# Relative-position bands: pads written once, narrower writes, and the halo's projections moved between two stages

### What is the reference?

```python
x = x + 0.5 * ffn(layernorm(x), gate_w, w1, w2, w3, sw1, sw2, sw3)
x = x + attn(layernorm(x), qkv_w, qkv_b, proj_w, proj_b, rel_emb)
x = x + 0.5 * ffn(layernorm(x), gate_w, w1, w2, w3, sw1, sw2, sw3)

def ffn(x):                      # 8 experts of width 352, the best 2 for each token; one shared, width 192
    y = sum(comb[:, e:e+1] * (silu(x @ w1[e]) * (x @ w3[e])) @ w2[e] for e in range(8))
    return y + (silu(x @ sw1) * (x @ sw3)) @ sw2

def attn(x):                     # b=4, n=512, 16 heads of 8
    qkv = (x @ qkv_w.T + qkv_b).reshape(b, n, 3, H, HD).transpose(2, 0, 3, 1, 4)
    q, k, v = qkv[0], qkv[1], qkv[2]
    logits = einsum('bhqd,bhkd->bhqk', q, k) / sqrt(8)
    # q is read a second time with batch and position regrouped; the logit of distance m is
    # q_pos . rel_emb[h, m] for |distance| < 100 and about -1e8 outside
    pos = _rel_pos_logits(q_pos, rel_emb).reshape(b, H, n, n)
    probs = softmax(logits + pos)
    return einsum('bhqk,bhkd->bhqd', probs, v) @ proj_w.T + proj_b
```

### What was edited?

The halo's projection, its two picks and its values (`v 0`) move from rounds of job 1 to the stretch between job 1 and the heads, where there are fewer warm-up transposes (3 and 3 in place of 12, 4 and 9). The afar picks and pieces come one round sooner. The second pick of `q` and the load of the exponential's table go behind the first four dots; halves of `halo` and `k` change the engine that copies them. `hi` and `lo` have three buffers in place of two. Job 0's shares turn into lines in round 10 in place of 5, and their two transfers go to SyncE's queue from ScalarE's. The pads of `rel_rows` are written once for each tile, ahead of all else; each write of four heads then carries 200 columns of 328 a head, a read waits for its own write and the pads, and all four writes of the first tile stand ahead of its reads.

```diff
@@ -79,8 +79,7 @@
 GATES_AT = [1, 16, 0]
 GATING_AT = [{1: (1,), 2: (2, 3, 4), 3: (5, 6)}, {17: (1, 2), 18: (3, 4), 19: (5, 6)}, {0: (1, 2, 3), 1: (4, 5, 6)}]
 SPREAD_AT = [(6,), (22,), (5,)]
-LINES_AT = [5, NU + 2, 5]
-LINES_OUT_AT, LINES_IN_AT = 6, 9
+LINES_AT = [10, NU + 2, 5]
 BY_LINES = [(1,), (1,), (1,)]
 
 
@@ -89,7 +88,7 @@
 PAD = P
 ROW = H * WIN
 CHUNK = 4 * WIN
-QUEUE = [(0, 0), (0, 1), (0, 2), (1, 0), (0, 3), (1, 1), (1, 2), (1, 3), (0, 4), (0, 5), (0, 6), (0, 7), (1, 4), (1, 5), (1, 6), (1, 7)]
+QUEUE = [(0, 0), (0, 1), (0, 2), (0, 3), (1, 0), (1, 1), (1, 2), (1, 3), (0, 4), (0, 5), (0, 6), (0, 7), (1, 4), (1, 5), (1, 6), (1, 7)]
 
 KEYS = [(max(0, qt * P - HALO), min(NK, (qt + 1) * P + HALO) - max(0, qt * P - HALO)) for qt in range(QT)]
 BAND_AT = [ROW * qt for qt in range(QT + 1)]
@@ -102,6 +101,7 @@
 FILLS = [sum((k0 > 0) + (k0 + count < KEY_TILES[qt] * P) for qt, (k0, count) in enumerate(KEYS[:n + 1])) for n in range(QT)]
 
 VW = 32
+HI_RING = 3
 
 SMALL_WIDTHS = (E, 2, 2, E * E, 4)
 SMALL_AT = [sum(SMALL_WIDTHS[:i]) for i in range(len(SMALL_WIDTHS) + 1)]
@@ -155,8 +155,6 @@
                     steps.append(("spread", k, SPREAD[4 * group + i - start]))
             if i == LINES_AT[k]:
                 steps.append(("lines", k))
-        if j == 0:
-            steps += [("lines_out",)] * (u == LINES_OUT_AT) + [("lines_in",)] * (u == LINES_IN_AT)
         for ahead in (5, 3, 1, 0):
             if 0 <= i - DOWN_LAG + ahead < len(jobs) * NU:
                 down_j, down_u = jobs[(i - DOWN_LAG + ahead) // NU], (i - DOWN_LAG + ahead) % NU
@@ -198,7 +196,7 @@
     for g in range(GROUPS + 2):
         if g < GROUPS:
             n = ROWS_OF_HEADS * g
-            steps += [("dot", n + i) for i in range(ROWS_OF_HEADS)]
+            steps += [("dot", n + i) for i in range(ROWS_OF_HEADS)] + [("pick", "q", 1), ("function", 1)] * (g == 0)
             steps += [("score", n), ("score", n + 1), ("low", n), ("low", n + 1), ("score", n + 2), ("score", n + 3), ("low", n + 2),
                       ("low", n + 3)]
             steps += {0: [("v", 1), ("warm", 8, COOL_BANK)], 1: [("fill", 1)], 2: [("xb",)]}.get(g, [])
@@ -242,9 +240,8 @@
     put((end - 1, ("drain", 0)), (end, ("back", 0)), *[(end, ("add", 0, t)) for t in AFAR + (HALO_TILE,)],
         *[(end, ("stat", 2, t)) for t in NORMS[2]], (end, ("variance", 2)), (end + 3, ("rsqrt", 2)),
         (end + 2, ("scale", 2)), (end + 4, ("turned", 0)), (end + 5, ("proj", "afar")),
-        (end + 7, ("pick", "afar", 0)), (end + 7, ("pick", "afar", 1)))
-    put(*[(end + 8 + m // 2, ("piece", m)) for m in range(PAIRS)])
-    put((end + 12, ("proj", "halo")), (end + 16, ("pick", "halo", 0)), (end + 17, ("pick", "halo", 1)), (end + 18, ("v", 0)))
+        (end + 6, ("pick", "afar", 0)), (end + 6, ("pick", "afar", 1)))
+    put(*[(end + 7 + m // 2, ("piece", m)) for m in range(PAIRS)])
     for i in range(2 * NU, 2 * NU + DOWN_LAG):
         rounds[i].append(("warm", 1, DOT_BANK, 2 * NU - 3))
     steps += sum(rounds, [])
@@ -253,8 +250,9 @@
     steps += [("piece", m) for m in range(PAIRS + 2, 2 * PAIRS)]
     for n, t in ((3, 0), (4, 1)):
         steps += [("add", 1, t), ("stat", n, t), ("variance", n), ("rsqrt", n)]
-    steps += [("warm", 12, DOT_BANK), ("scale", 3), ("scale", 4), ("turned", 1), ("warm", 4, DOT_BANK), ("proj", "k"), ("proj", "q"), ("function", 1), ("warm", 9, DOT_BANK)]
-    steps += [("pick", what, half) for half in range(2) for what in ("k", "q")]
+    steps += [("scale", 3), ("scale", 4), ("proj", "halo"), ("v", 0), ("warm", 3, DOT_BANK), ("turned", 1), ("pick", "halo", 0),
+              ("proj", "k"), ("proj", "q"), ("pick", "halo", 1), ("warm", 3, DOT_BANK)]
+    steps += [("pick", "k", 0), ("pick", "q", 0), ("pick", "k", 1)]
     steps += head_steps()
     return steps + sum(ffn_rounds(2), []) + [("drain", 2), ("back", 2)] + [("add", 2, t) for t in JOBS[2]]
 
@@ -270,7 +268,7 @@
 MISC_KINDS = ("flip", "gates", "spread", "lines", "back", "turned", "proj", "pick", "v", "piece")
 MISC = [step for step in in_order(*MISC_KINDS) if step != ("flip", 5) and not (step[0] == "piece" and step[1] >= PAIRS)]
 COMBS, JOINS, PROJS, PICKS, ADDS = (in_order(kind) for kind in ("spread", "join", "proj", "pick", "add"))
-PICK_BY_VECTOR = {"afar": 0, "halo": 1, "q": 0, "k": 1}
+PICK_BY_VECTOR = {"afar": (0, 0), "halo": (1, 0), "q": (0, 0), "k": (1, 1)}
 UP_BANK, Y_BANK, MISC_BANK, MISC_BANKS = 0, 4, 5, 3
 
 
@@ -376,7 +374,7 @@
         g = work[:, 0:G_RING, :]; gc = work[:, G_RING:, :]
         yT = sb("yT", [P, max(WIDTH)])
 
-        hi = sb("hi", [P, 2, NQ], F32R); lo = sb("lo", [P, 2, NQ], F32R)
+        hi = sb("hi", [P, HI_RING, NQ], F32R); lo = sb("lo", [P, HI_RING, NQ], F32R)
         q = sb("q", [P, NJ, NQ], F32R); k = sb("k", [P, NJ, NK], F32R)
         v = sb("v", [P, 3, H, VW])
 
@@ -414,7 +412,7 @@
         s_rows = [sem(f"s_rows{n}") for n in range(GROUPS)]; s_band = [sem(f"s_band{n}") for n in range(GROUPS)]
         s_s, s_sc, s_t, s_pT, s_pv = (sem(f"s_{n}") for n in ("s", "sc", "t", "pT", "pv"))
         s_low = [sem("s_low_vector"), sem("s_low_pool")]
-        s_blank = sem("s_blank")
+        s_blank = sem("s_blank"); s_pads_out = [sem(f"s_pads_out{qt}") for qt in range(QT)]
         s_keep, s_oback, s_orec, s_on, s_ot, s_onT, s_y2, s_xb, s_x2, s_out = (
             sem(f"s_{n}") for n in ("keep", "oback", "orec", "on", "ot", "onT", "y2", "xb", "x2", "out"))
 
@@ -514,8 +512,8 @@
 
         def picked(what, half):
 
-            by_vector = PICK_BY_VECTOR[what]
-            before = [step for step in PICKS[:PICKS.index(("pick", what, half)) + 1] if PICK_BY_VECTOR[step[1]] == by_vector]
+            by_vector = PICK_BY_VECTOR[what][half]
+            before = [step for step in PICKS[:PICKS.index(("pick", what, half)) + 1] if PICK_BY_VECTOR[step[1]][step[2]] == by_vector]
             return s_picked[by_vector], len(before)
 
         def piece_bank(m):
@@ -577,25 +575,32 @@
             sp.dma_start(rel, rel_d).then_inc(s_rel, 16)
             sp.dma_start(wide[:], wide_d).then_inc(s_wide, 16)
 
+            def rows_of_tile(qt):
+                return rows_d[qt].rearrange("(p h w) -> p h w", p=P, w=WIN)
+
             def write_rows(n):
                 qt, j = divmod(n, NJ)
                 for m in (2 * n, 2 * n + 1):
                     sp.wait_ge(*copied(m))
-                sp.dma_start(rows_d[qt].rearrange("(p w) -> p w", p=P)[:, j * CHUNK:(j + 1) * CHUNK],
-                             band[:, n * CHUNK:(n + 1) * CHUNK]).then_inc(s_rows[n], 16)
+                heads = band[:, n * CHUNK:(n + 1) * CHUNK].rearrange("p (h w) -> p h w", w=WIN)
+                sp.dma_start(rows_of_tile(qt)[:, j * ROWS_OF_HEADS:(j + 1) * ROWS_OF_HEADS, PAD:PAD + RW],
+                             heads[:, :, PAD:PAD + RW]).then_inc(s_rows[n], 16)
 
             def read_rows(n):
                 qt, j = divmod(n, NJ)
-                for m in (n, qt * NJ + (j + 1) % NJ):
-                    sp.wait_ge(s_rows[m], 16)
+                sp.wait_ge(s_pads_out[qt], 16)
+                sp.wait_ge(s_rows[n], 16)
                 src = bass.AP(rows_d.tensor, rows_d.offset + qt * P * ROW + j * CHUNK + PAD - (HALO - REACH), [[ROW - 1, P], [1, CHUNK]])
                 c0 = BAND_AT[qt] + j * CHUNK
                 sp.dma_start(band[:, c0:c0 + CHUNK], src).then_inc(s_band[n], 16)
 
-            lines_out(sp, 1)
-            for group in BY_LINES[1]:
-                shares_in(sp, 1, group)
+            for j in (0, 1):
+                lines_out(sp, j)
+                for group in BY_LINES[j]:
+                    shares_in(sp, j, group)
             sp.wait_ge(s_pad, 2)
+            for qt in range(QT):
+                sp.dma_start(rows_of_tile(qt)[:, :, 0:PAD], skew[qt][:, :, 0:PAD]).then_inc(s_pads_out[qt], 16)
             for back, n in QUEUE:
                 (write_rows, read_rows)[back](n)
             lines_out(sp, 2)
@@ -794,14 +799,14 @@
                 n = PROJS.index(("proj", what))
                 w = projected_from(what).shape[-1]
                 bias = bqk[:, 0:1] if what in ("q", "afar") else bks[:, 0:1]
-                if n >= 2:
-                    dve.wait_ge(s_pick, 2 * (n - 1))
+                if n >= HI_RING:
+                    dve.wait_ge(s_pick, 2 * (n - HI_RING + 1))
                 dve.wait_ge(s_hi, n + 1)
-                nc.vector.scalar_tensor_tensor(lo[:, n % 2, 0:w], bank[:, misc_bank("proj", what), 0:w], bias,
-                                               hi[:, n % 2, 0:w].bitcast(F32), ALU.add, ALU.subtract).then_inc(s_lo, 1)
+                nc.vector.scalar_tensor_tensor(lo[:, n % HI_RING, 0:w], bank[:, misc_bank("proj", what), 0:w], bias,
+                                               hi[:, n % HI_RING, 0:w].bitcast(F32), ALU.add, ALU.subtract).then_inc(s_lo, 1)
 
             def pick(what, half):
-                if PICK_BY_VECTOR[what]:
+                if PICK_BY_VECTOR[what][half]:
```

(17 more changed lines are left out.)

### Where does the old version spend its time?

The page is one execution under the profiler, slowest core; times in us unless marked ns, Lnnn a source line. Parts: engine busy times, 40 slices in busy tenths (PEclk is TensorE's granted clock), DMA queues, the critical chain, the costliest instruction groups (busy, mean ns, idle before and its releaser), DMA issues.

```text
span 162.2 us, 3327 instructions; the slowest of 8 cores (159.3 to 162.2 us)
## 1 busy us (share of the span) xinstructions
PE 152.0 (94%) x1083; PEld 128.0 (79%) x1083; DVE 89.9 (55%) x284; ACT 87.1 (54%) x219; POOL 84.2 (52%) x114
## 2 busy tenths in 40 slices
PE   7897899999999998999999999969999899999991
PEld 7796888788888797999984885536776799999970
DVE  0549665676997366445434279658853394333321
ACT  3375585577455743666506564526694545544420
POOL 3583399999557945555641105514330106568650
PEclk9999999999999999999999999999999999999999
DMA  3899998400000210039693899794000000300001
GB/s 83 183 301 315 319 317 257 142 0 4 2 0 0 71 64 0 0 141 356 151 324 67 275 333 330 159 349 180 0 2 4 0 0 8 129 0 4 0 0 32
DMA packets 7556, 19.90 MB, mean 123 GB/s; under 512 B 828, under 2 KB 3700, under 8 KB 7412
## 3 DMA queue, kind: packets, MB, share of 16 engines
q1 hardware_dynamic: 6976, 18.95, 37.2%
q10 hardware_dynamic: 564, 0.74, 1.6%
HBM read 14.16 MB, written 5.53 MB: 121 GB/s over the span
## 4 chain that ended last, share of the span: by engine, by line
PE 72%; DMA 13%; DVE 7%; issue 2%; ACT 2%; POOL 1%; DVEq 0%; POOLq 0%; ACTq 0%; SPq 0%
PE bank L1158 21%; PE bank L1116 11%; PE bank L1120 11%; PE bank L1117 11%; DMA rel_rows<-band 7%; DMA band<-rel_rows 4%; PE bank L1251 4%; PE bank L1275 3%; DVE xn L709 2%; PE bank L1135 2%; DMA x<-x_in 2%; PE bank L1217 1%; POOL rstd L631 1%; PE bank L1238 1%; PE bank L1128 1%
## 5 line engine op out<-in xcount | busy, mean ns | idle before, releaser
L644 POOL TENSOR_TENSOR g<-g,weight 128x256 f32<-128x256 f32 (+1 forms) x66 | 54.2, 838 | 31.1 <-PE bank L1158 10.5
L1116 PE MATMUL bank<-xhi,w_hi 128*128 128x256 f32 (+1 forms) x144 | 54.5, 378 | 1.1 <-ACT xhi L906 1.0
L927 ACT ACTIVATE th<-bank 128x256 f32<-128x256 f32 (+1 forms) x72 | 29.7, 412 | 35.6 <-PE bank L1120 34.3
L783 DVE TENSOR_TENSOR g<-th,bank 128x256 f32<-128x256 f32 (+1 forms) x66 | 29.5, 453 | 32.5 <-ACT th L927 30.2
L1158 PE MATMUL bank<-g,w 128*128 128x256 f32 (+1 forms) x144 | 46.5, 411 | 0.0
L1120 PE MATMUL bank<-xlo,w_hi 128*128 128x256 f32 (+1 forms) x144 | 42.6, 296 | 0.0
L1117 PE MATMUL bank<-xhi,w_lo 128*128 128x256 f32 (+1 forms) x144 | 42.5, 295 | 0.0
L1116 PEld LDWEIGHTS bank<-xhi,w_hi 128*128 128x128 f32 x144 | 26.9, 186 | 5.6 <-issue 1.1
L1117 PEld LDWEIGHTS bank<-xhi,w_lo 128*128 128x128 f32 x144 | 26.9, 187 | 3.2 <-issue 0.2
L1120 PEld LDWEIGHTS bank<-xlo,w_hi 128*128 128x128 f32 x144 | 26.8, 186 | 0.3 <-DVE xlo L715 0.3
L1158 PEld LDWEIGHTS bank<-g,w 128*128 128x128 f32 x144 | 22.7, 189 | 1.5 <-issue 0.6
(11 more groups left out here) (119 smaller groups left out, 205.4 us busy)
## 6 DMA issues: line engine op xcount, KB each, us to landing
rel_rows<-band SPq DMA_DIRECT2D x8, 656.0 KB, 9.6
band<-rel_rows SPq DMA_DIRECT2D x8, 656.0 KB, 7.4
band<-w_in SPq DMA_DIRECT2D x4, 384.0 KB, 8.0
sc<-pick_in SPq DMA_DIRECT2D x1, 1024.0 KB, 16.0
weight<-shares SPq DMA_DIRECT2D x2, 512.0 KB, 4.5
w<-w_in SPq DMA_DIRECT2D x2, 384.0 KB, 10.1
weight<-shares ACTq DMA_DIRECT2D x1, 712.0 KB, 6.3
band<-w_in SPq DMA_DIRECT2D x1, 512.0 KB, 10.1
```

The lines of the kernel that those rows point to most:

```text
L644: nc.gpsimd.tensor_tensor(gc[0:m, at, 0:w], g[0:m, n % G_RING, 0:w], weight[0:m, UNITS[u][0][0], 0:w], ALU.mult).then_inc(s_gc, 1)
L783: nc.vector.tensor_tensor(to, th[0:m, n % TH_RING, 0:w], h3, ALU.mult).then_inc(s_g, 1)
L927: nc.scalar.activation(th[0:m, n % TH_RING, 0:w], bank[0:m, b1, c1:c1 + w], ACT.Silu).then_inc(s_th, 1)
L1116: mm(out, hi_w[:, cols], hi_x, start=True, stop=False)
```

### How fast was the old version?

| what | before |
|---|---|
| time, median of 2 runs | 164.22 us (163.07 to 165.37) |
| the profiled execution's own time | 164.06 us |
| span of the profiled execution, slowest core | 162.2 us |
| busy PE / PEld / DVE / ACT / POOL | 94% / 79% / 55% / 54% / 52% |
| chain that ended last, by engine | PE 72%, DMA 13%, DVE 7%, ACT 2% |
| the chain's DMA, by line | rel_rows<-band 7%, band<-rel_rows 4% |
| rel_rows<-band, 8 of 656 KB | 9.6 us median to landing |
| band<-rel_rows, 8 of 656 KB | 7.4 us median to landing |
| granted TensorE clock | full in all 40 slices |

### What happened to the run time?

Run time went down by 1.3%.

The changed kernel takes 160.52 us (median of 11 executions, 160.22 to 162.38); the kernel before, timed beside it, takes 164.35 us (median of 10, 162.32 to 167.14). The ratio is 0.987, with a 95% interval of 0.983 to 0.991: 1.3% faster. What makes most of the other long executions of before long is a part of what the change takes away, as the experiments show.

The account below looks back on a forecast made before the run. The prediction took the DMA wait for the second tile's bands, not TensorE all the way, as the limit between the second and last jobs; 1 us from the job plus 2 us from that wait took 164.2 to 161.2 us, range 158.8 to 164.3.

Parts of the forecast that it names:

- The second job gives 1 us when the halo's work leaves it: Second feed-forward job, rounds filled by TensorE: moving the halo's work out saves an estimated 1 us, starting everything behind earlier.
- The halo's work on the way to the heads gives back what the first dot gains there, so that stretch stays the same: Before the heads: no wait for ScalarE's second q copy (0.59 us) or table load (1.28 us); VectorE halo copies cancel gains.
- Nothing from the shares' lines: Job 0's shares turned into lines later, on another queue: the prediction's sum held no term for this.
- Two us off the write stretch, paid by the wait of the second tile: Second tile's four band writes, 11.57 us: 2 to 3 us less, 2 us counted, capped by idle time before that tile.
- The stretch shrinks because fewer bytes are written: Second tile's band writes: each cut from 656 KB to 400 KB, so four need about 5.2 us, against 6.3 us at best.
- Short runs or the early pads make it slower, 166 us: DMA queue: per-packet cost, pads delaying first tile's reads past 95 us, writes over 11.57 us; about 166 us; slower: chance 0.08.

### Why the time came out as it did, and where the prediction missed

The changed kernel took 160.52 us where the kernel before took 164.35 us, a ratio of 0.987, and 161.2 us was predicted. The cause of the gain is in two parts, and the first pays only with the second. The moved steps and the later lines make each core 1.9 us shorter where it waits for no transfer (such cores ended at 160.1 us before, at 158.2 us after). The new order and width of the transfers, by which the relative logits go to memory and come back shifted, keep the cores from waiting for them: in 10 of its 11 executions no core ended above 159.2 us. In the eleventh one core ended at 160.4 us with a mean granted clock of 0.987; two other kernels without waits had one such execution in ten, no trace holds one, and its cause stays open. With the steps and lines changed but the old transfers kept, the kernel took 165.5 us on one chip and 165.8 us on another, slower than before at 163.3 and 162.25 us; in every execution some core ended 4 us or more above 158 us, and in both traces those cores waited for the second tile's bands. With the transfers changed alone it took 162.25 us against 163.3 us: only the waits went.

**The second job gives 1 us when the halo's work leaves it: held.** From the copy that drains the first job to the one that drains the second it is 0.9 us shorter, 28.75 us in place of 29.66 us.

**The halo's work on the way to the heads gives back what the first dot gains there, so that stretch stays the same: missed.** From the drain of the second job to the first dot it takes 8.91 us in place of 9.57 us. The halo's products stand where TensorE ran 19 more warm-up transposes (25 before, 6 after). About 0.4 us come from there: on core 5 of before the second normalised tile was ready at 90.18 us and its transpose started at 90.61 us, behind twelve warm-ups; on core 3 of after it was ready at 88.87 us and went out at 88.93 us, and the first copy of `q` ended 8.8 us after the drain of job 1 and not 9.2 us. The other 0.26 us come from the order of the picks: before, the products of `q`'s second half stood on TensorE between that copy and the first dot (0.36 us), after, the dot follows the copy by 0.10 us. The prediction's own two reasons for a gain do not hold. The first dot did not wait for ScalarE's second copy of `q`: it started at 95.68 us and that copy at 95.78 us. And the table load held up the first copy by nothing that can be seen, since the copy started 0.31 us after the last of its products did, in both kernels. What would give the gain back, the halo's copies, does not: the second of them moved to ScalarE (0.32 us at 91.45 us), and the first, 0.36 us on VectorE at 90.09 us, fell into a wait of that engine. (Both copies of `k` stay on VectorE, though the description of the change has one of them move.) What comes back is 0.2 us in the first tile, where the moved pick and the load now stand.

**Nothing from the shares' lines: missed.** The prediction had no term for them. TensorE waited about 1 us for the shares in round 5, which the waits of before list; with those lines moved alone, the first job ended 0.6 us sooner, and in the changed kernel 0.5 us.

**Two us off the write stretch, paid by the wait of the second tile: the mechanism was right, the term was put in every execution.** The prediction read the chain of the slowest core and took its 2.7 us wait as part of every execution. Five of the eight cores of that same profile did not wait at all. On the chip where most executions were taken, at least one core was late in 20 of 30 executions of before, on two others in 1 of 14 and 3 of 13. So in an execution without a late core the term is 0, and in a late one it is up to 6 us: the transfers alone are worth 1.0 us in the median of one chip. The size of the stretch was off as well: 2 to 3 us were to go, and on the waiting core 12.4 us from the fifth write to the fifth read became 3.5 to 4.8 us on all cores, most of which is margin that nobody waits for. (By the units that gave 5.2 us for the narrow writes, whole bands at 415 GB/s need 6.5 us and not 6.3 us, and the second tile's first score starts at 107.24 us and not 107.67 us; nothing hangs on either.) That 161.2 us came near 160.5 us is in part luck: the stages gave 1.9 us where 1 us was forecast, and the start, 164.2 us, held late executions as well: five of the ten of before timed beside the changed kernel lie above 165 us, and the other five at 162.3 to 163.3 us. Against those five the gain is about 2 us, the 1.9 us of the stages, and not 3.

**The stretch shrinks because fewer bytes are written: true, but not needed.** With narrow writes the fifth read goes out 3.2 to 5.0 us after the fifth write; waiting for one write and not two is 1.3 us of it (4.9 to 6.1 us with two). But with whole bands, two writes to wait for and only the first tile's four writes put ahead of its reads, the kernel took 160.35 us against 165.8 us with the old order on the same chip; with narrow writes in the old order 160.24 us. Either one is enough. The prediction looked at the size alone and gave the order no weight.

**Short runs or the early pads make it slower, 166 us: did not happen.** Writes in runs of 800 bytes landed 5.2 us after their issue in the median, whole bands 9.6 us, and the pads' 2 MB went out from 55 us on, in the gap ahead of the first band's write at 69.7 us: the first tile's reads were issued from 74.6 us on and its scores did not wait. The Trainium skill, "DMA: Bandwidth & Descriptors", Specifications, puts the least transfer for full rate at 512 bytes; both kinds of write are at or above that, and the traces agree: in the 3 us from the fifth write on, the cores of the changed kernel moved 296 to 377 GB/s, and with the new order and whole bands 294 to 353 GB/s.

What the prediction had not seen at all is that a late band costs more than its wait: where a core waited, its granted clock fell to half for some microseconds behind 8 of the 19 waits in the five traces that have any, and one wait of 2.6 us cost 3.0 us again behind it (with the steps and lines changed and the old transfers, core 0 at 163.9 us beside core 1 at 158.2 us). That goes far to explain why the steps without the transfers made the kernel slower: more cores waited, four in the trace where before had three, and the slowest of them lost 2.4 us to the wait and 2.9 us to the clock behind it, where the waits of before's trace left the clock full.

Why the old order with whole bands makes single cores slow stays open. There, each of the seven cores whose DMA engines had been nearly idle for the 1.5 us before the second tile's writes (busy share 0.02 to 0.15) moved 147 to 229 GB/s in the 3 us behind that and needed 11.4 to 12.9 us to its fifth read, and seven more with a share of 0.27 to 0.44 needed 11.1 to 12.1 us; with the new order and whole bands the share was 0.86 or more on every core, the rate 294 to 353 GB/s and the stretch 7.2 to 9.8 us. But three cores with a share of 0.67 to 0.79 needed 10.0 to 11.0 us as well, so the idle time is not all of it. That being busy is itself what keeps the rate was not tested; both could come from how two neighbours stand to each other.

### What carries over to other kernels?

Where a time is that of the slowest core, read a wait on all cores and in several executions before it enters a sum: a wait on one core of eight is a chance, not a term. Work that leaves the critical path brings the reader of a transfer forward too, so look at what margin the transfer had; here 1.9 us saved on TensorE turned into 2.2 and 3.5 us lost on two chips until the transfer was made safe. And an idle TensorE can cost again in clock what it cost in waiting.

### What did the runs show of the hardware?

Neighbouring cores (0 and 1, 2 and 3, and so on) can move very unequal amounts while both have writes waiting. With the steps and lines changed and the old transfers kept, in the 3 us after its own fifth write, core 0 moved 185 GB/s and core 1 389 GB/s, core 2 229 and core 3 410, core 6 173 and core 7 374, and only cores 4 and 5 were even (222 and 252); with whole bands and the new order all eight moved 294 to 340 GB/s. That the two compete for one rate is an inference, as no run had a core alone. The Trainium skill, "DMA: Bandwidth & Descriptors", Specifications, gives about 358 GB/s of memory rate for each core, half of 716 GB/s for a stack shared by two. The even case agrees nearly: with whole bands and the new order all cores were at 356 to 384 GB/s over the 6 us from 86 us in both traces of that kernel. The uneven one does not keep to the half: over the same 6 us core 3 moved 410 GB/s and its neighbour, core 2, 256 GB/s.

The granted clock does not fall after every wait. Core 5 of the profiled execution of before waited 2.7 us, TensorE was busy 0.96 of 2 us, and the clock stayed full; core 3 of the kernel with the steps alone waited 2.9 us, was busy 0.74 of the same 2 us, and was granted half from 110 to 114 us. Nor does it need a long idle stretch: with the lines alone moved, core 5 waited 1.5 us for a band, TensorE was idle for 0.3 us of it, and the clock fell from 108 us on:

```profile
106.00:108.00 2.00, 1.69 (x14) 0.85 (x12) 2.00 (x10) 0.61 (x2) 0.72 (x2) 1.00 1.00 391
108.00:110.00 2.00, 2.00 (x15) 1.24 (x15) 2.00 (x11) 0.80 (x2) 1.11 (x2) 0.59 0.99 409
```

What decides between these cases the runs do not show.
